# Adding the input by accumulating transfers issued by GpSimd, in a fused RWKV and mixture-of-experts kernel

## The diff under test

ScalarE no longer copies the input into `acc`. The first write to each tile of `acc` on VectorE becomes a plain write: a multiplication by the gate for tiles 0 and 1, a copy of the bias for tiles 2 and 3. Behind `finish_wkv` of the next step (for the last unit, behind `add_acc`), GpSimd issues four transfers of 128 KB, one for each tile, that read the input again from device memory and add it to `z` in SBUF. SyncE's load of the next unit no longer waits for the copy. GpSimd waits for all the transfers once, ahead of its loop in the second stage. The two buffers of statistics become one, and the scratch for descriptors of GpSimd's transfers grows from 256 to 512 bytes.

```diff
--- before.py
+++ after.py
@@ -108,7 +108,7 @@
         mm = sb("mm", [P, KC, U + 1])
         aa = sb("aa", [P, KC, U + 1])
         s_last = sb("s_last", [P, KC])
-        st1, st2 = sb("st1", [P, TU, 6]), sb("st2", [P, TU, 6])
+        st1 = st2 = sb("st1", [P, TU, 6])
         mv1, mv2 = sb("mv1", [P, TU, 2]), sb("mv2", [P, TU, 2])
 
 
@@ -164,7 +164,7 @@
         relu_g_ready = sem("relu_g_ready")
         xx_hi_ready = sem("xx_hi_ready")
         h2_ready = sem("h2_ready")
-        nrm2_ready, z_copied, x_kept = sem("nrm2_ready"), sem("z_copied"), sem("x_kept")
+        nrm2_ready, z_copied, x_added = sem("nrm2_ready"), sem("z_copied"), sem("x_added")
 
         xnT_lo_ready = sem("xnT_lo_ready")
         logits_read, dif_ready, gates_own, gate_hi_ready, gates_ready = (sem(n) for n in (
@@ -255,7 +255,6 @@
 
             def load_x(u):
 
-                sp.wait_ge(x_kept, u)
                 sp.wait_ge(xn_ready, u)
                 sp.wait_ge(nrm_ready, u)
                 sp.dma_start(xb[:, :].rearrange("p (t c) -> p t c", t=TU), x_u[u]).then_inc(x_loaded, 16)
@@ -647,12 +646,6 @@
             def copy_xn(u):
                 stand_alone(act, (xn_ready, u + 1))
                 act_fn(z[:, u, :], xn[:, :], ACT.Copy).then_inc(z_copied, 1)
-
-            def keep_x(u, par):
-
-                act.wait_ge(x_loaded, 16 * (u + 1))
-                from_zero(act, z_ready, u - 1)
-                act_fn(acc[:, par, :], xb[:, :], ACT.Copy).then_inc(x_kept, 1)
 
             def step(u, par, first=False, last=False):
                 if not first:
@@ -682,7 +675,6 @@
                     ln2_norm(u - 1)
                 exp_d(u)
                 if not last:
-                    keep_x(u + 1, 1 - par)
                     copy_xn(u + 1)
                 if not first:
                     h2_read(u - 1)
@@ -692,7 +684,6 @@
                         kv_out(u + 1, i)
 
             act.wait_ge(vec_loaded, 16)
-            keep_x(0, 0)
             split_hi(0)
             h_read(0)
             xn_read(0)
@@ -875,11 +866,13 @@
             def add_bias(u, par, i):
 
                 dve.wait_ge(bias_done, 2 * u + i + 1)
-                dve.wait_ge(x_kept, u + 1)
                 if i == 1:
                     dve.wait_ge(moe_added, 32 * u + 16)
                 a = acc[:, par, 2 * (1 - i) * C:2 * (2 - i) * C]
-                tt(a, a, ring[BIAS_F[i]][:, :], ALU.add).then_inc(acc_biased, 1)
+                if i == 0:
+                    copy(a, ring[BIAS_F[i]][:, :]).then_inc(acc_biased, 1)
+                else:
+                    tt(a, a, ring[BIAS_F[i]][:, :], ALU.add).then_inc(acc_biased, 1)
 
             def add_expert(u, par, i):
 
@@ -888,7 +881,7 @@
                 f, n = 2 * (i // 4) + i % 2, i % 4 // 2
                 t, q = 2 * (f // 8) + f % 2, f // 2 % Q
                 if i == 0:
-                    dve.wait_ge(x_kept, u + 1)
+                    from_zero(dve, z_ready, u - 1)
                     dve.wait_ge(gates_own, 14 * u + 14)
                 if i == 16:
                     dve.wait_ge(acc_biased, 2 * u + 1)
@@ -896,8 +889,12 @@
                     dve.wait_ge(moe_done, TU * Q * u + f + 1)
                 from_zero(dve, moe_added, 32 * u + i - 1)
                 a = tile(acc[:, par], t)
-                stt(a, moe_bank[f % 3][:, n * C:(n + 1) * C], gate[:, t, 2 * q + n:2 * q + n + 1], a,
-                    ALU.mult, ALU.add).then_inc(moe_added, 1)
+                y = moe_bank[f % 3][:, n * C:(n + 1) * C]
+                weight = gate[:, t, 2 * q + n:2 * q + n + 1]
+                if f < 2 and n == 0:
+                    ts_(a, y, weight, None, ALU.mult).then_inc(moe_added, 1)
+                else:
+                    stt(a, y, weight, a, ALU.mult, ALU.add).then_inc(moe_added, 1)
 
             def add_y(u):
 
@@ -1157,6 +1154,13 @@
                 pool.wait_ge(moe_added, 32 * (u + 1))
                 tt(z[:, u, :], z[:, u, :], acc[:, par, :], ALU.add).then_inc(z_ready, 1)
 
+            def add_x(u):
+
+                pool.wait_ge(z_ready, u + 1)
+                for t in range(TU):
+                    nc.gpsimd.dma_start(z[:, u, t * C:(t + 1) * C], x_u[u][:, t, :],
+                                        accum_op=ALU.add).then_inc(x_added, 16)
+
             def xx_low(u):
                 pool.wait_ge(xx_hi_ready, u + 1)
                 from_zero(pool, bias_done, 2 * u)
@@ -1207,6 +1211,8 @@
                 if not first:
                     add_acc(u - 1, 1 - par)
                 finish_wkv(u, None if last or second_last else u + 2)
+                if not first:
+                    add_x(u - 1)
 
             pool.wait_ge(consts_ready, 1)
             ln1_rstd(0)
@@ -1225,8 +1231,10 @@
             step(NU - 1, 1, last=True)
             ln2_rstd(NU - 1)
             add_acc(NU - 1, 1)
-
-
+            add_x(NU - 1)
+
+
+            pool.wait_ge(x_added, 16 * TU * NU)
             with pool.Fori(0, NU) as u:
                 for i in range(2):
                     pool.wait_ge(rv_ready, 2 * u + i + 1)
@@ -1268,7 +1276,7 @@
     arrays = {"x": a["attn_x"], "weights": weights, "vectors": vectors, "be": a["ffn_be"]}
     arrays = {k: np.ascontiguousarray(val) for k, val in arrays.items()}
 
-    nc = bacc.Bacc("TRN2", target_bir_lowering=False, num_devices=1, dynamic_dma_scratch_size=256)
+    nc = bacc.Bacc("TRN2", target_bir_lowering=False, num_devices=1, dynamic_dma_scratch_size=512)
     aps = [nc.dram_tensor(k, val.shape, mb.dt.float32, kind="ExternalInput").ap() for k, val in arrays.items()]
     aps.append(nc.dram_tensor(_OUT[0], _OUT[1], mb.dt.float32, kind="ExternalOutput").ap())
     rwkv_moe(nc, *aps)
```

## What the kernel has to compute

```python
def reference(x, ...):
    xn = layernorm(x)
    return x + attn(xn, ...) + ffn(xn, ...)

def ffn(x, We, be, Wg, bg):
    gates = softmax(x @ Wg + bg)
    topk_gates, topk_idx = top_k(gates, 2)
    topk_gates = topk_gates / sum(topk_gates)
    expert_out = einsum('nd,edo->neo', x, We) + be
    return sum(expert_out[topk_idx] * topk_gates)

def attn(x, ...):
    h = ln(x, ln1_w, ln1_b)
    # shift by one token, k, v, r projections, scan wkv
    x = x + r * wkv
    # ln2, shift, relu(xxx2 @ Wck)**2 @ Wcv, sigmoid(xxx2 @ Wcr)
    return x + rc * vv
```

## Baseline

| what | before |
|---|---|
| time, median of 3 (lowest to highest) | 598.61 us (598.34 to 599.83) |
| span of the profiled execution | 594.8 us |
| PE, PEld, DVE busy | 521.7 us (88%), 426.3 us (72%), 436.7 us (73%) |
| ACT, POOL busy | 303.1 us (51%), 245.9 us (41%) |
| chain that ended last | PE 61%, DVE 18%, issue 12%, POOL 5%, ACT 3%, DMA 1% |
| transfers | 14.07 MB, all issued by SyncE apart from instruction loads |
| `acc<-xb` on ACT (L655) | x8, 1065 ns each |
| `keep<-keep,acc` on POOL (L1158) | x8, 2402 ns each |

### One profiled run, no edit

One profiled execution on the slowest core, in us unless ns is written; L12 is line 12 of the kernel. 1 busy time (PEld: TensorE's weight loads), 2 busy tenths in 40 slices (PEclk: granted clock), 3 DMA queues, 4 the chain that ended last, 5 costly groups with the idle time before them and its releaser, 6 DMA issues.

```text
span 594.8 us, 8884 instructions
## 1 busy us (share of the span) xinstructions
PE 521.7 (88%) x2800; PEld 426.3 (72%) x2800; DVE 436.7 (73%) x1007; ACT 303.1 (51%) x425; POOL 245.9 (41%) x181
## 2 busy tenths in 40 slices
PE   1878787987977987988998987999999999999996
PEld 1656565865855865866766755788989889898985
DVE  2778999898979898998998798675363745546342
ACT  3756354664644664654565455264453544445351
POOL 5175674674664675665655624611010010101001
PEclk9889999999999999999999998899999999999999
DMA  8300100100100100100100000001010110000010
GB/s 311 120 2 0 35 3 0 37 0 1 35 2 0 36 0 1 35 1 0 35 1 0 0 2 0 1 1 37 1 37 0 36 37 0 35 0 35 0 36 35
DMA packets 9406, 14.07 MB, mean 24 GB/s; under 512 B 392, under 2 KB 8736, under 8 KB 8864
## 3 DMA queue, kind: packets, MB, share of 16 engines
q1 hardware_dynamic: 9376, 13.74, 6.5%
HBM read 9.55 MB, written 4.19 MB: 23 GB/s over the span
## 4 chain that ended last, share of the span: by engine, by line
PE 61%; DVE 18%; issue 12%; POOL 5%; ACT 3%; DMA 1%; DVEq 1%; POOLq 0%; ACTq 0%
PE bank L414 8%; PE bank L415 7%; PE bank L416 7%; PE bank L507 5%; PE bank L510 5%; PE bank L509 5%; PE bank L477 3%; PE bank L476 3%; DVE acc L899 3%; PE bank L475 3%; PE bank L310 2%; PE bank L312 2%; PE bank L311 2%; DVE w_hi L1074 1%; PE bank L492 1%
## 5 line engine op out<-in xcount | busy, mean ns | idle before, releaser
L899 DVE SCALAR_TENSOR_TENSOR acc<-bank,gate,acc 128x256 f32<-128x256 f32 x256 | 110.1, 473 | 23.4 <-PE bank L416 22.7
L414 PE MATMUL bank<-w_hi,xnT_hi 128*128 128x512 f32 x256 | 107.1, 419 | 19.2 <-DVE acc L899 19.2
L415 PE MATMUL bank<-w_lo,xnT_hi 128*128 128x512 f32 x256 | 102.6, 401 | 0.0
L416 PE MATMUL bank<-w_hi,xnT_lo 128*128 128x512 f32 x256 | 102.2, 399 | 0.0
L1234 POOL TENSOR_TENSOR keep<-keep,xn 128x512 f32 x16 | 20.4, 1296 | 180.9 <-DVE xn L1084 180.9
L724 ACT ACTIVATE acc<-bank 128x512 f32<-128x512 f32 x64 | 38.3, 598 | 81.4 <-PE bank L477 79.9
L414 PEld LDWEIGHTS bank<-w_hi,xnT_hi 128*128 128x128 f32 x256 | 49.0, 191 | 39.1 <-DVE acc L899 27.9
L507 PE MATMUL bank<-wcv_hi,w_hi 128*128 128x256 f32 x256 | 72.4, 283 | 4.5 <-DVE w_lo L1076 4.5
L1074 DVE CAST w_hi<-xb 128x512 fp32r<-128x512 f32 x64 | 31.3, 489 | 57.8 <-ACT xb L728 57.6
L510 PE MATMUL bank<-wcv_hi,w_lo 128*128 128x256 f32 x256 | 72.1, 282 | 0.0
L509 PE MATMUL bank<-wcv_lo,w_hi 128*128 128x256 f32 x256 | 71.8, 281 | 0.0
(11 more groups left out here) (154 smaller groups left out, 1209.6 us busy)
## 6 DMA issues: line engine op xcount, KB each, us to landing
xb<-x SPq DMA_DIRECT2D x8, 512.0 KB, 3.5
out<-keep SPq DMA_DIRECT2D x7, 512.0 KB, 2.8
keep<-weights SPq DMA_DIRECT2D x2, 1024.0 KB, 8.9
keep<-weights SPq DMA_DIRECT2D x1, 1272.0 KB, 12.5
keep<-weights SPq DMA_DIRECT2D x1, 1032.0 KB, 14.1
keep<-weights SPq DMA_DIRECT2D x1, 776.0 KB, 6.9
out<-keep SPq DMA_DIRECT2D x2, 256.0 KB, 2.1
vec<-vectors SPq DMA_DIRECT2D x1, 75.5 KB, 3.6
```

The lines of the kernel that those rows point to most:

```text
L414: mul(ps[:, :], xnT_hi[:, k, ts], wh(col, 2 * C), start=(k == 0), stop=False)
L415: mul(ps[:, :], xnT_hi[:, k, ts], wl(col, 2 * C), start=False, stop=False)
L416: last = mul(ps[:, :], xnT_lo[:, k, ts], wh(col, 2 * C), start=False, stop=(k == KC - 1))
L899: stt(a, moe_bank[f % 3][:, n * C:(n + 1) * C], gate[:, t, 2 * q + n:2 * q + n + 1], a, ALU.mult, ALU.add).then_inc(moe_added, 1)
```

## Timing with the edit

Change in run time: +8.9%.

The changed kernel takes 652.71 us (650.79 to 653.35) against 599.22 us for the kernel before, measured beside it: 1.089 times, with an interval of 1.0866 to 1.0913. It is 53 us slower.

The account below looks back on a forecast made before the run. VectorE (busy 39.2 of 43.00 us) and TensorE (38.25) were taken to bound the expert stage. 598.6 + 2.8 for delay - 1.0 for gain = 600.4, stated as 601.0 us for scatter in the issue price; range 595.5 to 611 us.

Parts of the forecast that it names:

- The price of an issue: GpSimd's cost to issue one transfer in the expert stage, estimated at 1.03 us from the smallest operation in the rows.
- four make 4.1 us: Four issues in a row on GpSimd before the next unit's subtraction: 4.1 us against 2.60 us idle, so 1.5 us later.
- The landing of the transfers is hidden: Landing of the input transfers costs no time, as nothing reads the sum before the final stage, where TensorE is the bound.
- The margin of TensorE: Normalised tile complete at 218.92, transposed by TensorE at 220.03: 1.1 us of the 1.5 us delay absorbed, 0.4 us a step left.
- seven steps: Steps of the expert stage in which the remaining delay of 0.4 us counts, 2.8 us in all.
- The gain from what was removed: ScalarE's input copies and an operand of VectorE's first additions: at most 0.4 us a unit, counted as 1 us in all.
- The copies on ScalarE: Eight input copies, about 1.06 us each, said to buy little: ScalarE's next sigmoid waits 0.59 us for VectorE's scan anyway.
- a pair of rows, 489 against 693 ns: Nearest pair for VectorE's first addition losing an operand, 512 columns; gave at most 0.4 us a unit.
- The slow side of the range: Issues of 1.5 us each: subtraction delayed 3.4 us, 2.3 us past TensorE's margin, time 613 us.

## Looking back

### Why the prediction was wrong

**The main cause.** The prediction gave 601 us (595.5 to 611) and the kernel took 652.7. It had the direction, but the size was off by 50 us. GpSimd keeps the descriptors of its transfers in a scratch, and the 512 bytes given to it hold those of one accumulating transfer of 128 KB. So the second, third and fourth issue of a unit each wait for the transfer before them to land. GpSimd idled 60.9 us in 24 such gaps, 2.5 us each. With nothing changed but the scratch (and a buffer of weights shared to make room for it, so that the channel mix runs the same instructions on other values) the kernel took 631.3 us with 1024 bytes and 10 gaps, 613.6 us with 2048 bytes and 3 gaps, and 606.7 us with 8704 bytes and one gap, at the end of the stage. From 512 to 8704 bytes that takes 652.7 - 606.7 = 46.0 us of the 53 off. 18 of the 24 gaps lie ahead of GpSimd work that the next step waits for, and they last 46.2 us together: each costs 46.0 / 18 = 2.6 us, its own length. Worked out in the same way, a gap cost 24.6 / 8 = 3.1 us with 1024 bytes and 6.9 / 3 = 2.3 us with 2048, so about its length in every case. The other 8 us are a second cost, told below. (The kernel before took 598.3 to 599.2 us beside these runs.)

**The price of an issue** was estimated at 1.03 us from GpSimd's smallest operation. The issue itself took 0.90 us, so this term was sized right. The step that failed is the sum over four: "four make 4.1 us". From the first issue to the end of the fourth the changed kernel took 11.0 us. A price for one operation was multiplied, and what stands between two of them was taken to be nothing.

**"The landing of the transfers is hidden", the prediction said, because nothing reads the sum before the final stage.** This was wrong for the same reason. No reader of the sum waits for the landing, but the next issue does. The median from issue to landing is 3.1 us, and in one step (226 to 240 us) the issues are 3.2 to 3.6 us apart. With plain writes of the same bytes in place of accumulating ones, three fit in 512 bytes and the kernel took 614.9 us. By the Trainium skill, "DMA: Bandwidth & Descriptors", section "Terms", a descriptor is 16 bytes and GpSimd writes its descriptors to rings in SBUF. The runs with more scratch are what shows that room there is the limit. The same page, section "Anatomy of one DMA — SWDGE (gpsimd) path", fits such a transfer as 2.0 us plus its bytes over 436 KB per us, which for 128 KB makes an estimate of 2.3 us: the plain writes agree (2.3 us), the accumulating ones take longer (3.1 us).

**The margin of TensorE.** The prediction gave the normalised tile 1.1 us before TensorE would stand still for it. In the changed kernel TensorE stood still for it for 7.0 us in one step and for 32.8 us in five steps together, and in that one step it then ran at the lower of its two clock levels (granted 0.51 from 244 to 249 us) before it was at 1.00 again. With 8704 bytes the tile came 1.0 us later than before and in no step did TensorE's matmuls wait for it: the margin was sized right, the delay wasn't. The prediction also counted seven steps; only six have the next unit's subtraction behind the issues. That is small beside the gaps.

**A cost that the prediction didn't have.** Even with room, the issues at this place cost 8 us: 606.7 us with 8704 bytes of scratch, against 598.8 us with the same scratch and the issues moved to GpSimd's longer wait, and 598.6 us without transfers. Without transfers, the difference of the two largest logits on VectorE (four columns, both inputs in SBUF) starts 0.17 us before GpSimd's subtraction ends. With GpSimd 1 us late it starts 1.2 us before that end, and it ends within 0.1 us of it: 1.27 us in place of 0.20. TensorE then waited 7.5 us in six steps for the gates, against 0.2 us without transfers and 0.4 us with the issues moved. That the placement costs the 8 us is shown, and this wait is nearly as long; that the stalls of VectorE make all of it wasn't measured apart from GpSimd's own lateness. By the Trainium skill, "SBUF — State Buffer", section "Who interferes with whom", a VectorE operation with two inputs in SBUF can't run beside a GpSimd operation that reads SBUF, and the one that starts second waits for the other's end; the trace agrees, with the 1.27 us above and its end.

**The gain from what was removed** was put at 1 us. None shows: with the transfers left out, the change took 598.6 us, 0.9997 (0.9983 to 1.001) of the kernel before. The copies on ScalarE lay ahead of a wait, as predicted: without them its sigmoid waited 1.83 us for VectorE's scan, where it was 0.59. VectorE's plain first writes are no shorter than the additions: from PSUM, the multiplication takes 476 ns against 474 with the sum, and the copy 684 against 677. This term was taken from a pair of rows, 489 against 693 ns, whose inputs lie in SBUF.

**The slow side of the range.** It was worked out for issues of 1.5 us. By the prediction's own terms that makes 598.6 + 7 * 2.3 - 1.0 = 613.7 us, which it rounded down to 613 and then left outside a range that ended at 611. In effect the issues took 11.0 / 4 = 2.7 us each.

### What to carry to other kernels

A GpSimd transfer costs its issue (0.9 us here) in the engine's order; when the scratch for descriptors is full, it also cost, in these runs, the landing of the youngest transfer under way. Count how many transfers the scratch holds before you issue several in a row, and remember that an accumulating one took three times the packets of a plain one. Put the issues where GpSimd already waits longest, and look at which small VectorE operations a shifted GpSimd operation will then meet. A step of the price list (such as "a plain write is cheaper than an addition") should come from rows with operands in the same memory.

### What the runs showed of the hardware

- Accumulating transfers of 128 KB: one at a time in 512 bytes of scratch, seven in 2048, 31 in 8704; plain ones: three in 512. With 1024 bytes the gaps came behind every third and, unexplained, behind the 7th and the 14th.
- A full scratch is waited for as a whole: in the run with 2048 bytes the gap was 2.76 us behind the seventh transfer, though four of the seven had been issued 44 us and more before.
- An accumulating transfer took 144 packets, 0.90 us of GpSimd and 3.1 us to land (3.8 us where four were issued in a row); a plain one of the same bytes 48 packets, 0.55 us and 2.3 us.
- A VectorE subtraction of four columns that started 1.2 us before the end of a GpSimd operation took 1.27 us and ended with it; one that started 0.17 us before the end took 0.20 us.
